# Decoder kernel: the second half's graph keep moved behind the last inverses, with five smaller moves in the instruction order

## What was changed

- `middle(1)` and `keep(1, ...)` of the graph's second half move from before to behind `pv` and `inverses` of step 14 (`LAST - 1`).
- Mask pairs 12 and 13, which GpSimd multiplied after the scatter of step 14, join pairs 14 and 15 behind the second half's kept similarities in step 15 (`LAST`).
- `grouping.find(dve, 0)` moves from the end of step 14 into the next stage, between the second moments and the second norm.
- On the DMA queue the loads of chunks 5 and 6 move ahead of the stores 4 and 5.
- Near that stage's end, `sums` of tiles 0 and 1 come before `low(8)` and `sums` of tiles 2 and 3 before `low(9)`.
- In the second attention, one projection of step 2 goes ahead of the scores of step 1, and the second half's `norm3.apply` is done in step 4 instead of step 5.

```diff
--- before.py
+++ after.py
@@ -785,14 +785,14 @@
                 pool.drain()
                 nc.gpsimd.tensor_tensor(c.less_sq[:], c.one_less[:], c.minus_two[:], ALU.pow)
 
-            MASKED_AT = {10: (0, 1), 12: (2, 3), 13: (4, 5), 14: range(6, c.masks.AFTER_QUERIES), LAST: range(c.masks.AFTER_OUTPUT, c.masks.PAIRS)}
+            MASKED_AT = {10: (0, 1), 12: (2, 3), 13: (4, 5), 14: range(6, c.masks.AFTER_QUERIES), LAST: range(c.masks.AFTER_QUERIES, c.masks.PAIRS)}
 
             def masks(s):
 
                 for pair in MASKED_AT.get(s, ()):
                     if pair == 0:
                         pool.wait_ge(s_kept, 1)
-                    if pair == c.masks.AFTER_OUTPUT:
+                    if pair == c.masks.AFTER_QUERIES:
                         pool.wait_ge(s_kept, 2)
                         pool.drain()
                     c.masks.mask(pool, pair)
@@ -866,9 +866,6 @@
                     masks(s)
                 if not rope and s == RANK_STEP + 1:
                     grouping.scatter(pool, 0)
-                    pool.drain()
-                    for pair in range(c.masks.AFTER_QUERIES, c.masks.AFTER_OUTPUT):
-                        c.masks.mask(pool, pair)
 
         @block.tensor
         def _(pe):
@@ -1066,12 +1063,14 @@
                 late = rope and s % STEPS
                 count = len(units(s + 2)) if s + 2 <= LAST else 0
                 ahead = max(count - 1, 0)
+                ahead_of_scores = 1 if rope and s == 0 else 0
+                proj(s + 2, range(0, ahead_of_scores))
                 if s < LAST:
                     scores(s + 1)
                 else:
                     last_output(range(0, 2))
                 if not late:
-                    proj(s + 2, range(0, ahead))
+                    proj(s + 2, range(ahead_of_scores, ahead))
                 first = 1 if rope and count else 2
                 transposes(s, range(0, first))
                 proj(s + 2, range(0, min(count, 1)) if late else range(ahead, count))
@@ -1392,7 +1391,7 @@
                     peaks(s + 1)
                 if rope and s % STEPS == 0 and s not in (0, TURN_STEP + 1):
                     output(s // STEPS - 1, 1, ring_bank("o", s // STEPS - 1, 1))
-                if rope and s == NORM_STEP + 1:
+                if rope and s == NORM_STEP:
                     weights.norm3.apply(dve, 1, weights.s_norm3)
                 if late and defers(s - 1):
                     pv(s - 1)
@@ -1410,9 +1409,6 @@
                     if not rope:
                         early(s)
                         search(ops)
-                    if not rope and s == LAST - 1:
-                        middle(1)
-                        keep(1, HALF_TILES[1])
                     if s < LAST - 1 and not (rope and count):
                         inverses(s + 1)
                 if not defers(s):
@@ -1425,8 +1421,9 @@
                 if s == LAST - 1 or s < LAST and late and count < 3:
                     inverses(s + 1)
                 if not rope and s == LAST - 1:
+                    middle(1)
+                    keep(1, HALF_TILES[1])
                     grouping.compare(dve, 0)
-                    grouping.find(dve, 0)
                 if not rope and s == KEEP_STEP - 2:
                     grouping.constants(dve)
                 if rope and s == PASS_STEPS - 2:
@@ -1914,12 +1911,12 @@
                 load(q)
             sp.wait_ge(s_turned, PAIRS)
             weights.first_loads(sp, "kqv")
-            for r in range(0, 6):
+            for r in range(0, 4):
                 store(r)
             sp.wait_ge(grouping.s_scattered[1], 16 * HALF_NT)
             for q in range(5, 7):
                 load(q)
-            for r in range(6, 8):
+            for r in range(4, 8):
                 store(r)
             for q in range(7, 9):
                 load(q)
@@ -2066,6 +2063,7 @@
             grouping.norm1.moments(dve, lambda t: c.x[:, t], 1)
             grouping.first_norm(dve, 1, HALF_TILES[1])
             grouping.second_moments(dve, 1)
+            grouping.find(dve, 0)
             grouping.second_norm(dve, 1, HALF_TILES[1])
             for k in range(KC):
                 dve.wait_ge(s_xt_hi, k + 1)
@@ -2079,11 +2077,12 @@
             grouping.compare(dve, 1)
             low(3)
             grouping.find(dve, 1)
-            for q in range(4, CHUNKS - 1):
+            for q in range(4, CHUNKS - 2):
                 low(q)
             weights.sums(dve, range(0, HALF_NT // 2))
+            low(CHUNKS - 2)
+            weights.sums(dve, range(HALF_NT // 2, HALF_NT))
             low(CHUNKS - 1)
-            weights.sums(dve, range(HALF_NT // 2, HALF_NT))
             weights.norm3.apply(dve, 0, s_norm3)
             turned3.dve(dve, range(1))
```

## The computation

```python
x = _layernorm(x + _L0_attn_ref(x, ...))         # 16 heads, causal softmax, biases
x = _layernorm(x + _L0_xattn_ref(ctx_512, x, ...))   # the graph, below
x = _layernorm(x + _L0_ffn_ref(x, ...))          # top-1 of 32 masked experts, below
x = _layernorm(x + _L1_attn_ref(x, ...))         # 16 heads, 4 key/value heads, rotary
x = _layernorm(x + _L1_xattn_ref(x, ctx_512, ...))
x = _layernorm(x + _L1_ffn_ref(x, ...))          # 16 experts, top 4, and a shared one

# the graph: keep the 76 best of 256 similarities of each row, sigmoid, symmetrise
threshold = jax.lax.top_k(sim, k)[0][:, :, -1:]
sparse_mask = (sim >= threshold).astype(sim.dtype)
A_learned = jax.nn.sigmoid(sim) * sparse_mask
A_learned = (A_learned + jnp.swapaxes(A_learned, -1, -2)) * 0.5
gamma = jax.nn.sigmoid(gamma_raw)
return (1.0 - gamma) * adj_raw + gamma * A_learned

# the masked experts: one ternary weight matrix, a mask for each of 32 experts
w_scaled = jnp.clip(jnp.round(weight / THRESH), -1.0, 1.0) * scale[:, None]
y = jnp.einsum('bsi,oi->bso', x, w_scaled * mask_e)
out = jnp.where(top1_idx == e_idx, y * top1_w[..., None], out)
```

## Baseline

| | before |
|---|---|
| median of 3 executions | 861.83 us |
| the profiled execution | 858.31 us |
| its span | 856.5 us |
| TensorE busy, share of the span | 794.1 us, 93% |
| VectorE | 593.3 us, 69% |
| ScalarE | 434.5 us, 51% |
| GpSimd | 511.5 us, 60% |
| mean granted TensorE clock | 0.982 |
| chain that ended last | PE 65%, DVE 16%, issue 8%, POOL 4% |

### One profiled run, no edit

The page is one execution under the profiler, slowest core; times in us unless marked ns, Lnnn a source line. Parts: engine busy times, 40 slices in busy tenths (PEclk is TensorE's granted clock), DMA queues, the critical chain, the costliest instruction groups (busy, mean ns, idle before and its releaser), DMA issues.

```text
span 856.5 us, 15027 instructions
## 1 busy us (share of the span) xinstructions
PE 794.1 (93%) x4839; PEld 691.0 (81%) x4839; DVE 593.3 (69%) x1688; ACT 434.5 (51%) x1218; POOL 511.5 (60%) x416
## 2 busy tenths in 40 slices
PE   8999999999999967998899899999985999999995
PEld 6878898788888866887788788889874688888884
DVE  5798888987767675626778877768647555555555
ACT  3473635546364457664557555676654532323233
POOL 6658396676949761522677526555612487676763
PEclk9999999999999999999899999999998899999998
DMA  7120623204044513686011011010001021111101
GB/s 222 64 101 8 215 98 124 99 2 148 1 148 124 173 50 124 173 238 155 27 57 56 0 56 57 1 57 25 26 5 35 13 56 41 51 45 47 53 27 49
DMA packets 64622, 65.28 MB, mean 76 GB/s; under 512 B 5600, under 2 KB 55600, under 8 KB 64560
## 3 DMA queue, kind: packets, MB, share of 16 engines
q1 hardware_dynamic: 63792, 62.40, 23.6%
q0 software_dynamic: 768, 2.10, 0.8%
HBM read 52.04 MB, written 12.45 MB: 75 GB/s over the span
## 4 chain that ended last, share of the span: by engine, by line
PE 65%; DVE 16%; issue 8%; POOL 4%; DVEq 2%; ACT 2%; DMA 1%; POOLq 0%; SPq 0%
PE bank L132 15%; PE bank L134 15%; PE bank L133 15%; PE bank L946 4%; PE bank L979 4%; PE bank L940 3%; PE bank L960 3%; DVE bank L1239 3%; PE bank L980 2%; POOL a_queries L774 2%; DVEq L1286 1%; DVE a_top L1288 1%; PE bank L1986 1%; PE bank L1987 1%; DVE sim L1214 1%
## 5 line engine op out<-in xcount | busy, mean ns | idle before, releaser
L1106 ACT ACTIVATE a_probs<-bank,a_neg_peak 128x128 f32<-128x128 f32 (+1 forms) x256 | 103.5, 429 | 98.9 <-DVE a_neg_peak L1239 98.2
L1239 DVE CUSTOM_DVE_ANT_0 bank<-bank,causal 128x128 f32<-128x128 f32 (+1 forms) x256 | 82.6, 392 | 34.7 <-PE bank L940 33.2
L1136 ACT ACTIVATE a_probs<-a_probs,a_row_inv 128x128 f32<-128x128 f32 (+1 forms) x256 | 92.1, 454 | 12.6 <-DVE a_row_inv L1247 12.4
L1114 ACT ACTIVATE a_probs_t<-bank 128x512 f32<-128x512 f32 x96 | 54.2, 601 | 63.7 <-PE bank L960 63.4
L979 PE MATMUL bank<-a_probs_t,a_vals 128*128 128x256 f32 x256 | 77.9, 387 | 4.0 <-DVE a_ot_lo L1259 3.3
L774 POOL TENSOR_TENSOR a_queries<-sim 128x512 f32<-128x512 f32 x32 | 41.0, 1282 | 63.7 <-DVE sim L1214 63.7
L2189 POOL TENSOR_TENSOR d_h_lo<-d_h,d_h_hi 128x512 fp32r<-128x512 f32 x40 | 51.8, 1296 | 45.6 <-ACT d_h_hi L2309 32.0
L2395 DVE TENSOR_TENSOR d_h<-d_silu,bank 128x512 f32<-128x512 f32 x40 | 27.6, 689 | 71.9 <-PE bank L134 70.5
L132 PE MATMUL bank<-a_wo_hi,a_ot_hi 128*128 128x256 f32 x256 | 73.8, 288 | 1.0 <-issue 1.0
L133 PE MATMUL bank<-a_wo_lo,a_ot_hi 128*128 128x256 f32 x256 | 72.4, 283 | 0.0
L134 PE MATMUL bank<-a_wo_hi,a_ot_lo 128*128 128x256 f32 x256 | 72.4, 283 | 0.0
(11 more groups left out here) (341 smaller groups left out, 2472.7 us busy)
## 6 DMA issues: line engine op xcount, KB each, us to landing
d_raw<-in_L_ffn_we_dram SPq DMA_DIRECT2D x48, 128.0 KB, 2.2
sorted_rows<-idle SPq DMA_DIRECT2D x2, 2560.0 KB, 11.0
raw_k<-in_L_attn_w_k_dram SPq DMA_DIRECT2D x8, 512.0 KB, 7.9
raw_q<-in_L_attn_w_q_dram SPq DMA_DIRECT2D x8, 512.0 KB, 6.9
raw_v<-in_L_attn_w_v_dram SPq DMA_DIRECT2D x8, 512.0 KB, 7.7
raw_o<-in_L_attn_w_o_dram SPq DMA_DIRECT2D x8, 512.0 KB, 4.0
kv<-_L_ffn_expert_masks_dram SPq DMA_DIRECT2D x16, 256.0 KB
kvt<-_L_ffn_expert_masks_dram SPq DMA_DIRECT2D x16, 256.0 KB
```

Of the source, the lines that this page charges most:

```text
L1106: nc.scalar.activation(probs[s % 2][:, i, at:at + width], c.banks[i][:, at:at + width], ACT.Exp, bias=neg_peak[:, n:n + 1], scale=-1.0, ac ...
L1136: last = nc.scalar.activation(part, part, ACT.Copy, scale=row_inv[:, s % 2, n + r:n + r + 1])
L1239: last = nc.vector.tensor_tensor_reduce(part, part, mask, -1.0, 3e38, ALU.add, ALU.min, neg_peak[:, n + r:n + r + 1])
```

## Measured

Run time went down by 1.3%.

The kernel after took 848.34 us (median of 4 executions, 846.74 to 849.15), the kernel before 860.59 us (median of 4, 855.51 to 862.08). The ratio is 0.9866, with a 95% interval from 0.982 to 0.9911: faster by about 11.5 us by the ratio, by 12.3 us by the medians. The profiled spans are 856.5 us and 846.8 us. A span runs from the first to the last instruction on the core; the device time is about 1.8 us longer.

What follows compares the result with a forecast made beforehand. TensorE was taken to bound the kernel, so only its idle time at five places counted: -3.3, -1.5, -3, -1 and -1.3 us sum to -10.1, expected as -9, so 853 us, range 849 to 858.

Steps and rivals of the forecast that it cites:

- Keep slowed by GpSimd: End of the first attention: keep takes about 1.7 us instead of 7.10 behind the inverses; TensorE resumes about 4 us earlier.
- Find: Between moments and norm: find costs 1.44 us and two small operations, mostly hidden by a 1.48 us wait; with keep, net -3.3 us.
- Earlier loads: In the chunks: TensorE's 1.5 us wait for the loaded rows goes, since the load is issued earlier; -1.5 us.
- Sums of the gathered rows ahead of the low parts of the last two chunks: End of the chunks: norm ready about 4 us sooner, ending TensorE's 3.1 us wait for it; -3 us.
- One projection ahead of the scores: Second attention, before the scores of step 1: the 2.9 us gap takes in one projection of 1.4 us; -1 us.
- The second half's third norm in step 4 instead of step 5: Second attention: a 3.3 us wait goes, about 1.4 us of VectorE work lands ahead of projections the next scores need; -1.3 us.
- The price for "the next wait behind": Whole kernel: some of the -10.1 us sum is taken by the next wait behind, so -9 us is expected.

## Looking back

### Why the prediction was right

The main cause of the gain is that TensorE, which bounds the kernel, stood idle in fewer and shorter gaps: 1.61 instead of 5.46 us at the end of the first attention, 1.45 instead of 2.9 us before the scores of step 1 of the second, and 1.9 us instead of 3.28 us around the third norm. The second part of it is TensorE's clock. In the trace of the kernel before it was at half speed for 3.4, 6.8 and 3.4 us at or behind these gaps, which cost about 6 us there (1.3, 3.0 and 1.7 us). The one trace of the kernel after took part of that back with half-speed stretches in other places. Over all executions of both kernels in a later timing on one chip (7 and 4), the mean of (1 - granted clock) x span fell from 18.4 to 12.7 us and the rest of the span from 839.6 to 832.6 us. By this estimate the clock is at most 5.7 us of 12.7 us (half speed costs nothing while TensorE is idle), and the other 7.0 us or more are shorter waits at full speed.

I predicted 853 us from 861.83 us, 8.8 us less, with a range of 849 to 858. The measured time was 848.34 us, a ratio of 0.9866 (0.982 to 0.9911) to the kernel before on its chip, 11.5 us less. That ratio times the 861.83 us I started from is 850.3 us, inside the range; the median itself lies 0.7 us below it. Direction and mechanism of the idle time were right; the clock was missing, several sizes were off, and that the total still came close is in part luck: the missing gain of the clock was larger than the -3 us that I gave to the sums and that the runs do not show, and code that did not change ran 2.5 us longer in the first trace.

- **Keep slowed by GpSimd: right.** I said that the 7.10 us of the four operations that keep the second half's similarities were GpSimd's interference and that they would take 1.7 us behind the inverses. They took 1.67 us. With only mask pairs 12 and 13 held back and keep in its old place they also took 1.67 us, and the last output came as early as with the full change. With only keep moved they took 1.67 us too, but TensorE then waited 2.56 us for GpSimd's split behind those masks. That TensorE could resume about 4 us earlier was the right size (3.9 us), as was the rest of the gap: the last low part waits for ScalarE's eviction and ends 0.1 us before TensorE goes on. The step left out the clock: the second bank of the last output stood 5.1 us earlier. It also credited the wrong half of the edit: with the masks held back, putting keep back in its old place changed nothing (ratio to the kernel before 0.9873 against 0.9865). And it was sized from a lucky trace: in four other traces with keep and masks unchanged the gap was 5.4 to 7.3 us.
- **Find (the search for each tile's expert, moved between moments and norm): right as a cost, with a gain left out.** Predicted about 0.7 us, measured 0.44 us between the turned masks and the turned x. With the masks held back, find's last copy, of 40 numbers, took 2.0 us beside them in its old place, and the second half's x was turned 1.3 us later in all.
- **Earlier loads: right in the trace I read it from, not in all.** Predicted 1.5 us for the wait for the rows of chunk 5, measured 1.71 us at that chunk in every trace. In two of eight traces a wait of 1 us for rows came back at chunk 7, and against five other traces with the old order the stretch of chunks gained 2.0 to 4.2 us where no wait returned. With the loads alone moved the kernel took 856.91 us against 859.32 us.
- **Sums of the gathered rows ahead of the low parts of the last two chunks: mis-sized, the step that failed most.** I predicted -3 us, from the 3.1 us wait for the norm. I took it for granted that the gathered rows would be there. VectorE waits for them in order, and the low part of chunk 8, which TensorE needs, stood behind. In one trace of the kernel after the rows of tile 1 came at 379.1 us and the stretch lost 0.9 us; in another they came before 376.5 us and it gained 3.2 us; two related traces gained 0.4 and 0.6 us. The term is about -0.8 us in the mean of the four, and the mean of the eight traces with the old order is -0.6 us on the same scale. So the move is worth about 0.3 us in these traces, not 3; whether it helps at all is not settled by the times.
- **One projection ahead of the scores: mis-sized.** Predicted -1 us for 1.4 us of matmuls in a 2.9 us gap. The traces showed -3.2 us, and ten idle matmuls in the same gap, with nothing moved, gave -3.0 us in the trace (but no gain in the time of the kernel, 859.68 us against 858.66 us). The gain in the trace is the clock, which no longer fell behind the gap; the projection itself mostly came back as a 1.1 us wait for evictions. Against four more typical traces of the unchanged place, where the clock fell for half as long, the gain is 1.9 us.
- **The second half's third norm in step 4 instead of step 5: mis-sized.** Predicted -1.3 us. The cost was as said (1.3 us on the scores of step 6, the norm's four operations at 1.38 us instead of 4.40 us beside GpSimd's splits), the gain was 3.5 us where the clock fell once either way and 5.2 us where it did not fall any more: net -2.2 or -3.9 us. Alone it took 858.01 us against 859.32 us.
- **The price for "the next wait behind": about 1 us was taken off the sum of 10.1 us.** It paid in part for the sums; but the missing clock term, 1.3 to 3.0 us in the trace for each of the three gaps, outweighed both, which is why the measured gain was larger than forecast.

What stays open: the sum of the parts timed alone (masks 4.7, projection 5.2, norm3 1.9, loads 2.3 us, each the ratio's distance from 1 times the kernel before's median) is 14.1 us, more than the 11.5 us of all together, and the projection alone is faster in time than its trace explains by 2 us. The intervals of single parts are about 2 us wide to each side. Part of the difference lies behind the second attention, where no edit was made: at an unchanged gap of 2.1 us near 630 to 645 us the clock fell in all seven traces of the kernel after and its variants, and in two of the seven others (with only the projection, and with only the norm moved). The code from the last scores to the end took 0.7 to 2.5 us longer in those nine traces than in the kernel before, within 0.1 us of it in the other five. Why a change further ahead decides this is not shown.

### What to carry to other kernels

An operation on VectorE that is several times slower than its twins elsewhere in the same trace (here 7.10 against 1.67 us) may be waiting for GpSimd, as here: look at whether each of its operations ends with a GpSimd instruction, move either of the two, and look first at which other instruction stands behind the moved one. Price an idle gap of TensorE not at its length but at its length and what the clock takes behind it (1.3 to 3.0 us more here, in the executions in which it fell). Idle matmuls in the gap tell in a trace whether it is the clock or the work, but they need not make the kernel faster (0.9984 here), and a half-speed stretch that is gone in one place can come back in another: compare the mean granted clock of many executions. Size a term from several traces of the kernel before; one trace was lucky at two of these places and unlucky at a third. Before an operation that waits for a DMA is put ahead of one that is ready, look at when that DMA lands in several executions, not in one.

### What the runs showed of the hardware

- The half-speed stretches were 3.41, 6.83 or 10.24 us long in the clock's record, and which gaps had one varied between executions. Behind the 2.9 us gap before the scores of step 1 there was one in all five traces with that gap (from 416.8, 414.6, 415.5, 418.0 and 420.8 us) and in none of the nine in which it was filled or shortened to 1.5 us or less. The 1.9 us gap before step 6 had one in five of seven traces, the 3.3 us gap of step 5 in five of six, the unchanged 2.1 us gap behind the second attention in nine of fourteen.
- In the kernel before, the work between 416.8 and 423.6 us at half speed kept the scores of step 2 back by 3.0 us, by the run with idle matmuls. The page "TensorE: Matmul & The Clock Gate" of the Trainium skill, in its list of terms, gives half the throttled time as the penalty at this rate, by which the estimate is 3.4 us for 6.83 us; the trace is near it, as the first 0.7 us were idle.
- Four two-input operations of VectorE (128x256 each) took 1.67 us alone, 7.10 us beside three GpSimd instructions and 9.03 us beside four. A short operation lost most in proportion: a cast of 1x40 numbers took 0.17 us alone and 2.0 us beside a mask of 2.12 us; norm3's four scalings took 1.38 us alone and 4.40 us beside the splits.
- A gather of the same rows, issued at the same place in the program, had its second tile's rows ready within 7.4 us of the first issue in one execution (371.70 to 379.1 us) and within 4.5 us in another (371.97 to 376.5 us), with stores on the same DMA engines.
